# Attention with mixture-of-experts block: Q/K projections spread over the attention units

### What does this kernel compute?

```python
q = _proj(x, Wq, bq).reshape(B, h, d, H * W).transpose(0, 1, 3, 2)
k = _proj(x, Wk, bk).reshape(B, h, d, H * W).transpose(0, 1, 3, 2)
v = _proj(x, Wv, bv).reshape(B, h, d, H * W).transpose(0, 1, 3, 2)
scores = jnp.einsum('bhnd,bhmd->bhnm', q, k) * scale
attn = jax.nn.softmax(scores, axis=-1)
out = jnp.einsum('bhnm,bhmd->bhnd', attn, v)
...
x = x + _L0_conv_ref(_ln_c(x), ...)
t = _to_tokens(x)
t = t + _L0_ffn_ref(_ln_t(t), ...)
```

### Which lines change?

For pairs 1 to 3, the twelve matmuls of each of a pair's four projections are done in three steps of four, one in each of the last twelve units of the pair before, into PSUM bank 1 of `O`. ScalarE moves a finished projection, with its bias, to a buffer in SBUF; GpSimd splits it into high and low parts, half a head at a time, once per output block. Output blocks 0 to 22 of an image all use bank 0 of `O`, and later ones alternate. ScalarE's copy of an output block stands ahead of the exponential of an odd unit, where it stood behind that of an even one. The buffer shares memory with the output weights `wo`, which are loaded anew for each image. VectorE no longer splits these projections; its statistics of the next image stand in single units.

```diff
@@ helpers
-RING = NT + PAIRS * 4 + 2 * UNITS
+RING = NT + 4 + 2 * UNITS
...
+GROUPS = 4 * (PAIRS - 1)
+CHUNKS = 8 * (PAIRS - 1)
+GROUP_UNITS = 3
+FIRST_GROUP = 4
+ALTERNATE = 22
+STATISTICS_AT = (9, 13, 19, 21, 23, 25, 27, 29)
...
+def group_part(s):
+
+    n = s % UP - FIRST_GROUP
+    if n < 0 or s // UP == PAIRS - 1:
+        return None
+    return s // UP + 1, n // GROUP_UNITS, n % GROUP_UNITS
...
+        with nc.sbuf_tensor("stage", [P, 2, 4, 512], F32) as stage:
+            pass
         wo = sb("wo", [P, 2, KC, C], F32R)
...
+        def o_bank(m):
+
+            return m % 2 if m >= ALTERNATE else 0
@@ sync
-            def duplicate_k(j, p):
+            def duplicate_k(j, p, odd):
 
                 for r in range(2):
-                    sp.wait_ge(ring_lo, j * RING + ring_proj(p, r) + 1)
...
+                    sp.wait_ge(head_lo, j * CHUNKS + chunk_of(p, odd, r) + 1)
+                    duplicate_head(odd, r)
...
+                    if p == PAIRS - 1:
+                        sp.wait_ge(head_lo, b * CHUNKS + CHUNKS - 8 * (1 - odd))
+                        sp.dma_start(wo[:, odd, :, :].bitcast(F32), wo_dram[:, odd, :, :]).then_inc(wo_in, 16)
@@ gpsimd
+                def split_head(c):
+
+                    p, odd, n = c // 8 + 1, c % 8 // 4, c % 4
...
+                    raw = stage[rows, p % 2, n, :]
...
+                    if n == 0:
+                        pool.wait_ge(s_filled, b * UNITS + UP * (p - 1) + NT * (odd + 1))
+                    pool.wait_ge(o_sum, b * BLOCKS + c + 1)
+                    pool.wait_ge(stage_filled, b * GROUPS + group_of(p, n) + 1)
+                    nc.gpsimd.tensor_copy(hi, raw).then_inc(head_hi, 1)
+                    pool.wait_ge(head_hi, b * CHUNKS + c + 1)
+                    nc.gpsimd.tensor_tensor(lo, raw, hi.bitcast(F32), ALU.subtract).then_inc(head_lo, 1)
...
+                    if m < CHUNKS:
+                        split_head(m)
@@ scalar
+            def stage_group(j, p, r):
+
+                act.wait_ge(group_filled, j * GROUPS + group_of(p, r) + 1)
...
+                nc.scalar.activation(stage[:, p % 2, r, :], O[:, 1, :], ACT.Identity,
+                                     bias=bqk[:, 1 - r // 2, p:p + 1]).then_inc(stage_filled, 1)
...
                     act.wait_ge(ring_filled, b * RING + ring_probs(s - 3, 1) + 1)
+                    if s % 2 == 1 and 0 <= (s - 7) // 2 < ALTERNATE:
+                        copy_output((s - 7) // 2)
                     exponentials(b, s - 1)
-                    if s < UNITS and s % UP == 0:
-                        high_of_proj(b, s // UP)
-                    if s >= 8 and s % 2 == 0:
+                    if s % 2 == 0 and (s - 8) // 2 >= ALTERNATE:
                         copy_output((s - 8) // 2)
-                    high_of_probs(b, s - 2)
+                    high_of_probs(b, s - 2, 0)
+                    if last_of_group(s):
+                        stage_group(b, *group_part(s)[:2])
+                    high_of_probs(b, s - 2, 1)
@@ vector
-                        low_of_proj(b, p, beside)
...
+                def beside_unit(s):
+
+                    if s in STATISTICS_AT and not last:
...
+                        statistics(0, b + 1, i, xt[:, i, :])
@@ tensor
+            def project_group(j, p, r, part):
+
+                if r == 0 and part == 0:
+                    pe.wait_ge(wqk_in, j * (16 * (PAIRS - 1)) + 16 * p)
...
+                if part == 0 and group_of(p, r) > 0:
+                    pe.wait_ge(stage_filled, j * GROUPS + group_of(p, r))
+                steps = [(c, h, l) for c in range(KC) for h, l in HL]
+                size = len(steps) // GROUP_UNITS
+                for n in range(part * size, part * size + size):
+                    c, h, l = steps[n]
+                    last_mm = nc.tensor.matmul(O[:, 1, :], wqk[:, 2 * (1 - r // 2) + h, c, :],
+                                               nT[:, l, c, (r % 2) * 512:(r % 2) * 512 + 512],
+                                               start=(n == 0), stop=(n == len(steps) - 1))
+                if part == GROUP_UNITS - 1:
+                    last_mm.then_inc(group_filled, 1)
...
-                        if m >= 2:
+                        if 1 <= m <= ALTERNATE:
+                            pe.wait_ge(o_copied, b * BLOCKS + m)
+                        if m == ALTERNATE + 1:
+                            pe.wait_ge(stage_filled, b * GROUPS + GROUPS)
+                        if m > ALTERNATE + 1:
                             pe.wait_ge(o_copied, b * BLOCKS + m - 1)
...
-                                O[:, m % 2, 0:QC],
+                                O[:, o_bank(m), 0:QC],
...
-                    if s % UP == 0:
-
-                        product_with_v(m, 0)
-                        product_with_v(m, 1)
-                        project_pair(b, s // UP)
-                        turn_probs(b, s - 2, 0)
-                        product_with_v(m, 2)
-                        product_with_v(m, 3)
-                        inverse_sums(m)
-                        scores(b, s)
-                        turn_probs(b, s - 2, 1)
-                    else:
-                        scores(b, s)
-                        turn_and_multiply(s - 2, -1 if s % UP == UP - 1 and s < UNITS - 1 else m, half)
+                    scores(b, s)
+                    if group_part(s) is not None:
+                        project_group(b, *group_part(s))
+                    turn_and_multiply(s - 2, m, half)
```

More of the change, by code:

```diff
@@ L27, with ring_proj, group_of, last_of_group @@
 QC = 2 * P
-RING = NT + PAIRS * 4 + 2 * UNITS
+RING = NT + 4 + 2 * UNITS
 def ring_norm(i):
     return i
-def ring_proj(p, r):
-    return NT + 4 * p + (2 * (UP * p - 2) if p else 0) + r
+def ring_proj(r):
+    return NT + r
 def ring_probs(u, c):
-    return NT + 4 * min(PAIRS, (u + 2) // UP + 1) + 2 * u + c
-def turned_bits(nc, out, in_, ident):
-    return nc.tensor.transpose(out.bitcast(F32R), in_.bitcast(F32R), ident.bitcast(F32R))
+    return NT + 4 + 2 * u + c
+GROUPS = 4 * (PAIRS - 1)
[4 more added lines that the diff above has]
+STATISTICS_AT = (9, 13, 19, 21, 23, 25, 27, 29)
+def group_of(p, r):
+    return 4 * (p - 1) + r
+def group_part(s):
[3 more added lines that the diff above has]
+    return s // UP + 1, n // GROUP_UNITS, n % GROUP_UNITS
+def last_of_group(s):
+    part = group_part(s)
+    return part is not None and part[2] == GROUP_UNITS - 1
+def chunk_of(p, odd, n):
+    return 8 * (p - 1) + 4 * odd + n
 def split_weights_dram(nc):
@@ L56, in split_weights_dram @@
     wv = nc.dram_tensor("wv_split", [P, 2, KC, C], F32).ap()
-    return wqk, wv
+    wo = nc.dram_tensor("wo_split", [P, 2, KC, C], F32).ap()
+    return wqk, wv, wo
 EARLY_AT = [50, 52, 54, 55, 57, 59]
@@ L84, with turned_bits @@
 PICKS = 3 * (CAP // 8)
+def turned_bits(nc, out, in_, ident):
+    return nc.tensor.transpose(out.bitcast(F32R), in_.bitcast(F32R), ident.bitcast(F32R))
 def pick_step(nc, dve, n, work, best, pos, picked):
@@ L118, in attention @@
               xt, V, PT, w1, w2, idx, gates):
-    wqk_dram, wv_dram = split_weights_dram(nc)
+    wqk_dram, wv_dram, wo_dram = split_weights_dram(nc)
     rinv_rows = nc.dram_tensor("rinv_rows", [H - 1, N], F32).ap()
@@ L210, in attention @@
         wqk_in = sem("wqk_in")
-        k_dup = sem("k_dup")
+        k_dup = [sem(f"k_dup{i}") for i in range(2)]
+        wo_out = sem("wo_out")
+        wo_in = sem("wo_in")
+        group_filled = sem("group_filled")
+        stage_filled = sem("stage_filled")
+        head_hi = sem("head_hi")
+        head_lo = sem("head_lo")
         t_out = [sem(f"t_out{i}") for i in range(2)]
@@ L331, in load_first_pair, with duplicate_head, duplicate_first_k @@
                 sp.dma_start(w0.bitcast(F32), wqk_dram[0]).then_inc(w0_in, 16)
-            def duplicate_k(j, p):
+            def duplicate_head(odd, r):
+                cols = slice(r * 512, r * 512 + 512)
+                rows, other = slice(D * odd, D * odd + D), slice(D * (1 - odd), D * (1 - odd) + D)
+                sp.dma_start(kd[other, odd, :, cols].bitcast(F32),
+                             kd[rows, odd, :, cols].bitcast(F32)).then_inc(k_dup[odd], 16)
+            def duplicate_first_k(j):
                 for r in range(2):
-                    sp.wait_ge(ring_lo, j * RING + ring_proj(p, r) + 1)
-                    cols = slice(r * 512, r * 512 + 512)
+                    sp.wait_ge(ring_lo, j * RING + ring_proj(r) + 1)
                     for odd in range(2):
-                        rows, other = slice(D * odd, D * odd + D), slice(D * (1 - odd), D * (1 - odd) + D)
-                        sp.dma_start(kd[other, odd, :, cols].bitcast(F32),
-                                     kd[rows, odd, :, cols].bitcast(F32)).then_inc(k_dup, 16)
+                        duplicate_head(odd, r)
+            def duplicate_k(j, p, odd):
+                for r in range(2):
+                    sp.wait_ge(head_lo, j * CHUNKS + chunk_of(p, odd, r) + 1)
```

(138 more changed lines are left out.)

### What did one profiled run look like?

One profiled execution on the slowest core, in us unless ns is written; L12 is line 12 of the kernel. 1 busy time (PEld: TensorE's weight loads), 2 busy tenths in 40 slices (PEclk: granted clock), 3 DMA queues, 4 the chain that ended last, 5 costly groups with the idle time before them and its releaser, 6 DMA issues. The chain is left out here.

```text
span 3099.1 us, 49509 instructions
## 1 busy us (share of the span) xinstructions
PE 2991.5 (97%) x18052; PEld 2584.5 (83%) x18052; DVE 2262.2 (73%) x3547; ACT 1835.8 (59%) x3353; POOL 1115.0 (36%) x1127
## 2 busy tenths in 40 slices
PE   6999999999999999999999999999988999999998
PEld 4888888888888888888888888888877788888886
DVE  6888688668768886886887788778856565555653
ACT  4876678468848766784787477567743333333332
POOL 2225123412522252244135132513455443443443
PEclk9999999999999999999999999999979999999999
DMA  7122221321132232213212312321134565666563
GB/s 245 39 62 102 74 62 52 118 68 40 57 110 72 62 109 70 66 52 116 70 39 79 121 39 66 116 64 57 45 120 101 122 152 135 130 151 142 126 152 59
DMA packets 121619, 283.66 MB, mean 92 GB/s; under 512 B 22464, under 2 KB 30656, under 8 KB 110656
## 3 DMA queue, kind: packets, MB, share of 16 engines
q1 hardware_dynamic: 92736, 213.72, 21.1%
q0 software_dynamic: 28672, 67.13, 11.6%
HBM read 173.08 MB, written 74.15 MB: 80 GB/s over the span
## 5 line engine op out<-in xcount | busy, mean ns | idle before, releaser
L901 DVE TENSOR_TENSOR PT<-ring,PT 128x512 fp32r<-128x512 f32 x1024 | 662.0, 685 | 137.2 <-ACT PT L594 132.5
L1070 PE MATMUL O<-PT,V 128*128 128x256 f32 x4096 | 674.2, 290 | 0.0
L594 ACT ACTIVATE PT<-ring 128x512 fp32r<-128x512 f32 x1024 | 584.0, 601 | 148.3 <-PE O L1070 70.6
L826 DVE TENSOR_REDUCE nmax<-S 128x1 f32<-128x1024 f32 x512 | 619.8, 1211 | 37.2 <-PE S L1017 37.1
L1017 PE MATMUL S<-kd,qs 128*128 128x512 f32 x2048 | 597.9, 414 | 12.7 <-ACT prob L585 10.0
L1070 PEld LDWEIGHTS O<-PT,V 128*128 128x128 f32 x4096 | 576.9, 189 | 39.0
L585 ACT ACTIVATE prob<-S,nmax 128x1024 f32<-128x1024 f32 x512 | 573.2, 1120 | 48.7 <-DVE nmax L826 48.7
L506 POOL COPY oS<-oHL 64x256 f32<-64x256 f32 x256 | 100.5, 392 | 1235.1 <-ACT oHL L651 1227.8
L50 PE MATMUL ring<-ident,prob_words 128*128 128x128 f32 x4096 | 479.7, 241 | 25.9 <-DVE PT L901 21.3
L50 PEld LDWEIGHTS ring<-ident,prob_words 128*128 128x128 f32 x4096 | 423.1, 141 | 63.3 <-issue 51.6
L1017 PEld LDWEIGHTS S<-kd,qs 128*128 128x128 f32 x2048 | 346.6, 189 | 70.5 <-ACT prob L585 16.5
(11 more groups left out here) (156 smaller groups left out, 4066.4 us busy)
## 6 DMA issues: line engine op xcount, KB each, us to landing
kd<-kd SPq DMA_DIRECT2D x128, 256.0 KB, 3.7
xt<-w_dram SPq DMA_DIRECT2D x32, 1024.0 KB, 8.0
wqk<-wqk_split SPq DMA_DIRECT2D x24, 1024.0 KB, 4.8
xt<-x_dram SPq DMA_DIRECT2D x16, 1024.0 KB, 7.4
Rs<-rinv_rows SPq DMA_DIRECT2D x56, 256.0 KB, 3.4
PT<-wv_split SPq DMA_DIRECT2D x7, 2048.0 KB, 8.1
oT<-x_dram SPq DMA_DIRECT2D x24, 512.0 KB, 3.6
out_dram<-oT SPq DMA_DIRECT2D x48, 256.0 KB, 8.1
```

Of the source, the lines that this page charges most:

```text
L594: nc.scalar.activation(PT[:, 0, u // 2 % 2, 4 * c:4 * c + 4, u % 2 * P:u % 2 * P + P], ring[:, k % 2, :].rearrange("p (m q) -> p m q", m=4 ...
L826: nc.vector.tensor_reduce(nmax[:, s:s + 1], S[:, s % 2, :], AX.X, ALU.max, negate=True).then_inc(max_done, 1)
L901: nc.vector.tensor_tensor(PT[:, 1, here[0], here[1], here[2]], ring[:, k % 2, :].rearrange("p (m q) -> p m q", m=4), PT[:, 0, here[0], her ...
L1070: last_mm = nc.tensor.matmul(O[:, m % 2, 0:QC], V[:, t, head // 2, 2 * (head % 2):2 * (head % 2) + 2, :].rearrange("p h d -> p (h d)"), PT ...
```

### How fast was the old version?

| quantity | value |
|---|---|
| time, median of 3 runs | 3095.84 us (3094.35 to 3105.36) |
| profiled execution | 3101.2 us |
| its span | 3099.1 us |
| TensorE busy | 2991.5 us, 97% |
| VectorE busy | 2262.2 us, 73% |
| ScalarE busy | 1835.8 us, 59% |
| GpSimd busy | 1115.0 us, 36% |
| granted TensorE clock, mean | 0.988 of full speed |

### What happened to the run time?

The kernel needs nearly the same time, 0.38% less.

The changed kernel takes 3092.42 us (median of 14 runs, 3081.35 to 3100.12), the kernel before 3101.15 us beside it (14 runs, 3094.35 to 3111.22). The ratio is 0.9962, 95% interval 0.995 to 0.9973: faster by 0.38%, less than the 0.5% that the chances drew as their bound, and inside the forecast range.

A forecast was written before the change was run, and what follows sets the result against it. TensorE itself was taken to bound the attention units. The terms -35 (boundaries), +8 (steps) and +18 (shared bank) gave -9 us, and with a little back from smoother units 3085 us, between 3055 and 3110.

The forecast's parts named there:

- the chances: For the whole kernel's time: faster by over 0.5% 0.42, within 0.5% 0.44, slower 0.14.
- Each of 24 pair boundaries loses 1.47 us, 35 us in all, and the change removes it: Around a pair's 48 projection matmuls TensorE loses 1.47 us of 17.70; with 24 such places the change can remove 35 us.
- Every step pays a third of 0.09 us for standing alone, 8 us in all: Four matmuls between other work cost 0.09 us extra; full price 26 us in all, a third expected, about 8.
- The shared bank costs 0.46 us in five odd units of an image, 18 us: In five odd units without a step, the output product waits 0.46 us for ScalarE's copy of the block before: 18 us.
- In odd units with a step, the matmuls hide the copy: Where a unit has a step, its extra matmuls hide the wait for ScalarE's copy of the shared output bank.
- the feared 0.2 us in 17 units: Slower case: the shared bank's copy also comes late in odd units with a step, 17 per image at 0.2 us: +27.
- Work off VectorE buys nothing by itself, and GpSimd has room for the splits: Taking work off VectorE alone gains nothing; GpSimd's splits add 2.2 us per block, fitting the 5.2 us of two units.

### Why was the prediction right in size, and where its terms were off?

An image's attention is 64 units, counted from 0 and each measured from its scores to the next; a step is four of the matmuls that the change spreads. The main cause of the measured 0.38% is a gain of some 45 us at the boundaries between head pairs, of which new waits on ScalarE give back 35.

- *Each of 24 pair boundaries loses 1.47 us, 35 us in all, and the change removes it.* So it was: units 15 and 16 together took 17.69 us before with 5.22 + 11.01 us of work in them, and 6.13 us after, with 0.91 for a step. What the 1.47 us consists of was not taken apart. The term was too small, though: the unit behind the boundary was slow as well (units 17, 33 and 49 on average 0.17, 0.96 and 0.15 us over 2.61), another 10 us over eight images, and the one boundary that was read didn't show the second of these.
- *Every step pays a third of 0.09 us for standing alone, 8 us in all.* This step of the prediction failed in its mechanism. Thirty of the 36 steps of an image cost nothing: 3.52 - 2.61 = 0.91 us, where four matmuls in a run take 0.92. Six steps cost 0.31 us each, 15 us over eight images, as the first step of the second and fourth projection waits for ScalarE to move the projection before out of the bank. With that move put ahead of both of ScalarE's evictions (its copies of turned probabilities out of the ring banks), these units fell from 3.84 to 3.53 us.
- *The shared bank costs 0.46 us in five odd units of an image, 18 us.* Measured 0.49 us in just these five, 20 us. With output blocks 6, 14 and 22 in the other bank the waits were gone and the kernel took 3072.08 us, 0.9906 of before.
- *In odd units with a step, the matmuls hide the copy.* They do: these units take 3.52 us, like the even ones, so the feared 0.2 us in 17 units didn't come. With twelve matmuls in one unit of three, the uncovered units rose from 5 to 16 and the kernel took 3147.58 us.
- *Work off VectorE buys nothing by itself, and GpSimd has room for the splits.* GpSimd had: over 268 us it was busy 137.19 instead of 91.61, 1.9 us more per output block, where 2.2 were forecast. Of VectorE the first part is borne out at the boundaries: with VectorE making most of the low parts again and the statistics in other units, units 15 and 16 together still took 6.12 us. But that kernel took 3102.91 us, as slow as before, mostly in units behind three subtractions an image that took 1.26 to 2.47 us instead of 0.69 beside long instructions of GpSimd (unit 19 took 3.47 us for 3.10), and in unit 32 behind the moved statistics (3.01 for 2.61).

The measured terms are -35 - 10 + 15 + 20 = -10 us, the forecast ones -35 + 8 + 18 = -9. Two errors, 10 us missed at the boundaries and 7 us at the steps, nearly cancelled, so that the two sums lie so close is luck. From unit 3 to unit 63 the traces gained 16.0 us over the eight images; of the other 6 some 2.6 lie in unit 4, which took 2.88 us before and 3.52 with its step, and the rest is spread over many small differences.

Outside these units the profiled execution lost 8 us again: 2.4 at the start, where the first scores begin 1.6 us later and the first eight matmuls of scores take 3.63 us instead of 2.06, at half the clock from 68.2 to 71.6 us; 0.9 behind the last image's units; and 4.6 in the ends of images, where two of the profiled execution after and one of that before ran at half the clock (see below). At the start a store of the output weights now stands ahead of the first copies of K in the DMA queue, and TensorE's wait for them is 2.82 us instead of 1.12 (that the store causes it is argued from the traces, not tried apart). At an equal mean clock of 0.989, two runs of before took 3096.54 and 3095.41 us and two of the change 3083.15 and 3083.27, 13 us between them, so part of the distance to the 9 us between the medians goes with the clock.

### What carries over to other kernels?

Where one engine is busy all the time, moving a lump of its work away from the place where it stalls gains what it loses around the lump. The size of the pieces mattered here only for the waits that they cover: a piece of twelve matmuls added 2.73 us to its unit, where twelve in a run take 2.75. The distance between like instructions, unit by unit, shows the gain and each new wait to a hundredth of a microsecond. A buffer that is given up to make room turns into a wait wherever nothing stands between its last use and its next: look for the units that the filler doesn't reach, and whether the buffer is idle in just those. In an in-order queue, an instruction whose input is ready belongs ahead of one that still waits, as ScalarE's move of a finished projection did here (3.84 to 3.53 us in six units of an image).

### What did the runs show of the hardware?

TensorE's clock fell to half at the end of some images, and not the same ones in each execution. Two windows of ten microseconds of the changed kernel at the ends of two images (window, its length, then busy time and count of TensorE, its weight loads, VectorE, ScalarE, GpSimd; granted clock; DMA share; GB/s), and under them, from TensorE's timeline, the first and the third scores of the image that follows each:

```profile
906.00:916.00 10.00, 10.00 (x41) 9.03 (x42) 3.35 (x6) 2.42 (x5) 0.00 (x0) 0.50 0.00 0
1186.00:1196.00 10.00, 10.00 (x79) 8.89 (x78) 3.48 (x7) 4.37 (x9) 0.00 (x0) 1.00 0.01 2
...
907.22 2.06 PE L1126 MATMUL S<-kd,qs 128*128 128x512 f32 x4
...
915.16 3.49 PE L1126 MATMUL S<-kd,qs 128*128 128x512 f32 x8
...
1190.34 1.17 PE L1126 MATMUL S<-kd,qs 128*128 128x512 f32 x4
...
1194.84 1.16 PE L1126 MATMUL S<-kd,qs 128*128 128x512 f32 x4
```

TensorE is busy throughout in both, with the transposes, the gate's products of 16 columns and the first scores of the next image; before both windows it had done the same transposes and gate's products, from 898.26 us on and from 1182.73 us on. The second window begins some 4 us earlier in its image, so like stretches are the better measure: from the first scores to the third TensorE took 7.94 us at 0.50 and 4.50 at 1.00. The levels are those that the Trainium skill gives in "TensorE: Matmul & The Clock Gate", Part 1, 1.2 and 2.4 GHz, and the trace agrees with 0.50 and 1.00. From the scores of unit 63 to those of unit 3 of the next image the half clock costs some 5 us (89.0 and 88.9 us for 84.0). The time of a run goes with its mean clock: the change took 3081.35 us at 0.990 and 3100.12 at 0.983.

With the low parts on VectorE, a subtraction of 64x512 with both inputs in SBUF took 0.69 us as a rule, but 1.33 while GpSimd added two tiles (2.98 us, where the change shows 2.54 for the same two), and 2.39 beside an instruction of GpSimd of 64x1024 (3.09 us), where it ended 0.55 us after that one. "SBUF — State Buffer", section "SBUF: two separate sides", of the Trainium skill says that such an operation and one of GpSimd take turns at a shared pair of ports, each for a whole instruction; these rows agree, as do the long subtractions at three places of each image. Where a subtraction began first, as in units 21 and 37, it took 0.69 us and GpSimd's addition of 64x256 took 1.24 instead of 0.73.
